# Mask of twelve key blocks in spare stack rows, both preparations rearranged, and the first expert network's output bias between the first expert's steps

### What is the reference?

```python
# layer 1, feed-forward: 15 routed experts, top 3
yexp = jnp.einsum('etf,edf->etd', a, fc2_w) + fc2_b[:, None, :]
y = jnp.einsum('etd,te->td', yexp, comb)

# layer 2, attention
q_mean = q.reshape(b, NH, nb, BS, D).mean(axis=3)
k_mean = k.reshape(b, NH, nb, BS, D).mean(axis=3)
block_scores = jnp.einsum('bhid,bhjd->bhij', q_mean, k_mean) / np.sqrt(D)
block_mask = block_scores > THRESH
full_mask = jnp.broadcast_to(block_mask[:, :, :, None, :, None], ...) | eye
scores = jnp.where(full_mask, jnp.einsum('bhid,bhjd->bhij', q, k) * SCALE, -jnp.inf)
attn = jax.nn.softmax(scores, axis=-1)
...

# layer 3, attention
q, k, v = (heads(Wq, bq), heads(Wk, bk), heads(Wv, bv))
q, k = _apply_rope(q, cos, sin), _apply_rope(k, cos, sin)
```

### What does the change do?

Attention of layer 2: stack rows 51 to 62 of each half held no data. Now the query stack holds there the mask of the first twelve blocks of keys and the key stack a one-hot row for each of those blocks. They come by 16 and 2 transfers in the preparation. The score matmul then sums the mask itself for the first 768 of 1024 keys, and the separate mask matmul stays for the last 256.

Preparations of layers 2 and 3: the three casts to bf16 of queries and keys move from VectorE and GpSimd to ScalarE; VectorE and GpSimd keep the subtractions. Query stacks are cleared ahead of time, together with the key stacks, during earlier layers. In the block of the preparation only chunks 0 and 1 are stored and a quarter of the rows is loaded; the rest is stored and loaded in the block of the attention. The value bias of layer 3 is one matmul of 512 columns for each chunk instead of four of 128.

First expert network: chunks 0 and 1 of the routing weights are turned first; the other turns and the products with the output biases come between the first expert's steps, in banks of their own.

```diff
@@ gated_experts, TensorE
-            if rows:
-                for g in range(CHUNKS):
-                    wait_from(pe, comb_copied, g - 1)
-                    for j in range(TPC):
-                        mm = pe.transpose(y_ps[g % 2][0:rows, j * P:(j + 1) * P], comb[:, g * TPC + j, 0:rows],
-                                          c.ident[:, :])
-                    mm.then_inc(comb_turned, 1)
-                pe.wait_ge(comb_copied, CHUNKS)
-                for g in range(CHUNKS):
...
-                pe.wait_ge(bias_added, CHUNKS)
...
+            for g in range(2 if rows else 0):
+                turn_comb(g)
...
+                    if rows and isinstance(e, int) and e == 0:
+                        if g in (1, 2):
+                            turn_comb(g + 1)
+                        if g:
+                            out_biases(g - 1)
+                if rows and isinstance(e, int) and e == 0:
+                    out_biases(CHUNKS - 1)
@@ narrow_clears (GpSimd, during an earlier layer)
+    queries = pieces(q_stack[:, :, :].rearrange("p n i -> p (n i)").bitcast(F32), 0.0)
...
+    return queries + keys + pieces(v[:, :], filling)
@@ narrow_prepare (layer 3), ScalarE
+            for g in range(CHUNKS + 1):
+                cast(0, g - 1, 1)
+                cast(1, g - 1, 1)
+                cast(1, g - 1, 2)
+                cast(0, g - 1, 2)
+                if g < CHUNKS:
+                    cast(0, g, 0)
+                    cast(1, g, 0)
+                    copy_v(g)
@@ narrow_prepare (layer 3), VectorE
+            for g in range(CHUNKS):
+                rope(0, g)
+                if g:
+                    second_rest(g - 1)
+                rope(1, g)
+                first_rest(g)
+            second_rest(CHUNKS - 1)
@@ blocked_prepare (layer 2), ScalarE
             for g in range(CHUNKS):
...
+                copy_full(0, g)
+                cast(0, g, 0)
+                if g:
+                    cast(1, g - 1, 2)
+                copy_full(1, g)
+                cast(1, g, 0)
...
+                cast(0, g, 1)
...
+                cast(1, g, 1)
+                cast(0, g, 2)
@@ blocked_prepare (layer 2), GpSimd
-            pool.memset(q_stack[:, :, :].rearrange("p n i -> p (n i)").bitcast(F32), 0.0).then_inc(cleared, 1)
@@ blocked_prepare (layer 2), SyncE
-            for g in range(CHUNKS):
+            def move_masks(b):
+                sp.wait_ge(mask_step, 3 * b + 2)
+                for h in range(2):
+                    for slot in range(4):
+                        first = 64 * h + NBLK * slot
+                        sp.dma_start(q_stack[mask_rows(h), b * HEADS // 2 + slot:(b + 1) * HEADS // 2:4, :],
+                                     far[first:first + MASK_ROWS, :, :].rearrange("p (f b) i -> p f (b i)", f=2)
+                                     ).then_inc(masks_moved, 16)
...
+            for g in range(2):
                 for k in range(2):
                     sp.wait_ge(split[k], 5 * g + 5)
                     store_rows(sp, scratch, parts, written, k, g)
                 if g == 1:
-                    sp.wait_ge(cleared, 3)
-                    load_rows(sp, scratch, (q_stack, k_stack), written, stacked, 0)
+                    load_rows(sp, scratch, (q_stack, k_stack), written, stacked, 0, 0)
+                    move_masks(0)
+            move_masks(1)
+            sp.wait_ge(hot_moved, 32)
+            sp.wait_ge(masks_moved, 16 * 8 * BATCH)
@@ blocked_attention, SyncE
-            load_rows(sp, scratch, (q_stack, k_stack), written, stacked, 1)
+            for g in range(2, CHUNKS):
+                for k in range(2):
+                    sp.wait_ge(split[k], 5 * g + 5)
+                    store_rows(sp, scratch, parts, written, k, g)
+            for b, part in ((0, 1), (1, 0), (1, 1)):
+                load_rows(sp, scratch, (q_stack, k_stack), written, stacked, b, part)
@@ blocked_attention, a step of the second pass
+                    inside = (2 * jj + s + 1) * P <= MASK_ROWS * BLK
                     for h in range(2):
-                        pe.matmul(out[h][:, at:at + 2 * P], k_stack[rows_of(h), gp, keys],
-                                  q_stack[rows_of(h), gp, q], start=True, stop=False)
-                    for h in range(2):
+                        mm = pe.matmul(out[h][:, at:at + 2 * P], k_stack[rows_of(h), gp, keys],
+                                       q_stack[rows_of(h), gp, q], start=True, stop=inside)
+                    for h in range(0 if inside else 2):
```

More of the change, by code:

```diff
@@ L357, in _, with turn_comb, out_biases @@
                 pe.sem_inc(first, 1)
-            if rows:
-                for g in range(CHUNKS):
-                    wait_from(pe, comb_copied, g - 1)
-                    for j in range(TPC):
-                        mm = pe.transpose(y_ps[g % 2][0:rows, j * P:(j + 1) * P], comb[:, g * TPC + j, 0:rows],
-                                          c.ident[:, :])
-                    mm.then_inc(comb_turned, 1)
-                pe.wait_ge(comb_copied, CHUNKS)
-                for g in range(CHUNKS):
[L367 to L372, removed]
-                pe.wait_ge(bias_added, CHUNKS)
+            def turn_comb(g):
+                wait_from(pe, comb_copied, (0, 0, 1, 3)[g])
+                for j in range(TPC):
+                    mm = pe.transpose(c.bank(7 if g == 1 else 6)[0:rows, j * P:(j + 1) * P], comb[:, g * TPC + j, 0:rows],
+                                      c.ident[:, :])
+                mm.then_inc(comb_turned, 1)
+            def out_biases(g):
+                pe.wait_ge(comb_copied, max(g + 1, (2, 2, 4, 4)[g]))
+                wait_from(pe, bias_added, (0, 1, 0, 2)[g])
+                for j in range(TPC):
+                    t = g * TPC + j
+                    mm = pe.matmul(c.bank(6 if g == 2 else 7)[:, j * P:(j + 1) * P], comb_t[:, t * P:(t + 1) * P],
+                                   out_bias[:, :], start=True, stop=True)
+                mm.then_inc(bias_ready, 1)
+            for g in range(2 if rows else 0):
+                turn_comb(g)
             def down(n, g, k, e):
@@ L404, in _, with copy_comb @@
         def _(act):
-            for g in range(CHUNKS if rows else 0):
+            def copy_comb(g):
                 act.wait_ge(comb_turned, g + 1)
-                act.copy(comb_t[:, g * BANK:(g + 1) * BANK], y_ps[g % 2][0:rows, :]).then_inc(comb_copied, 1)
+                act.copy(comb_t[:, g * BANK:(g + 1) * BANK], c.bank(7 if g == 1 else 6)[0:rows, :]).then_inc(comb_copied, 1)
+            for g in range(2 if rows else 0):
+                copy_comb(g)
             def part(e, k, use):
@@ L415, in part @@
                                    bias=w[k][:, 3 * P:3 * P + 1] if biased else 0.0).then_inc(gated_ready, 1)
+                    if rows and isinstance(e, int) and e == 0 and g in (1, 2):
+                        copy_comb(g + 1)
             each_part(act, part)
@@ L425, in _, with add_bias @@
         def _(dve):
-            for g in range(CHUNKS if rows else 0):
+            def add_bias(g):
                 dve.wait_ge(bias_ready, g + 1)
+                wait_from(dve, added, g + 1 if g < CHUNKS - 1 else 0)
                 x = c.x[:, g * TPC:(g + 1) * TPC, :].rearrange("p t d -> p (t d)")
-                dve.tensor_tensor(x, x, y_ps[g % 2], ALU.add).then_inc(bias_added, 1)
-            if rows:
-                dve.wait_ge(bias_added, CHUNKS)
+                dve.tensor_tensor(x, x, c.bank(6 if g == 2 else 7), ALU.add).then_inc(bias_added, 1)
             def add(n, g, e):
@@ L463, in part @@
                         add(n - 1, CHUNKS - 1, e - 1)
+                    if rows and g and isinstance(e, int) and e == 0:
+                        add_bias(g - 1)
+                if rows and isinstance(e, int) and e == 0:
+                    add_bias(CHUNKS - 1)
+                    dve.wait_ge(bias_added, CHUNKS)
             each_part(dve, part)
@@ L1398, in narrow_prepare @@
-def narrow_prepare(nc, c, w, tables, q_stack, k_stack, v, diag, stacked, parts):
-    rotated = tables is not None
+    pairs = slice(b * HEADS // 2 + 4 * part, b * HEADS // 2 + 4 * part + 4)
+    for k, stack in enumerate(stacks):
+        rows = scratch[k][:, :, b * SEQ:(b + 1) * SEQ].rearrange("(h d) r t -> (d r) h t", d=DH)
+        for h in range(2):
+            heads = rows[:, 8 * part + h:8 * part + 8:2, :]
+            for lo, hi, at in ((0, TOP_AT, 0), (TOP_AT, ROWS, TOP_AT + 3)):
+                sp.dma_start(stack[64 * h + at:64 * h + at + hi - lo, pairs, :],
+                             heads[lo:hi]).then_inc(stacked[2 * b + part], 16)
@@ L1409, in narrow_prepare, with take_rest @@
+def take_rest(eng, rest, src, part, step, at):
+    eng.wait_ge(step, at)
+    eng.tensor_tensor(rest, src, part, ALU.subtract).then_inc(step, 1)
+def narrow_prepare(nc, c, w, tables, q_stack, k_stack, v, stacked, parts):
+    cos, sin, bias, v_bias = tables
     with ExitStack() as ctx:
         def sem(what):
```

(118 more changed lines are left out.)

166 lines of the change are left out of this document (40 added, 126 removed).

### Where does the old version spend its time?

How to read it: one execution, slowest core, us unless ns; L and a number is a source line. 1 busy time by engine, 2 the same in 40 slices (tenths; PEclk the granted TensorE clock), 3 DMA queues, 4 the chain that set the end, 5 groups by cost and what they waited for, 6 DMA issues and landing times. The chain is left out here.

```text
span 2124.7 us, 43296 instructions
## 1 busy us (share of the span) xinstructions
PE 1718.8 (81%) x17411; PEld 978.7 (46%) x17411; DVE 1433.8 (67%) x2796; ACT 1034.6 (49%) x1919; POOL 166.8 (8%) x144
## 2 busy tenths in 40 slices
PE   4535679998999299965599989999686698886998
PEld 2424334444444266643144555555453344444665
DVE  5788556656664567777988877781327888844766
ACT  4323256655664222232288877878421266672221
POOL 0000001201121110022000000000015000000000
PEclk9767789999999599986599999999887699997999
DMA  1000000000000000018100000000105500000001
GB/s 40 1 0 0 29 1 1 2 1 1 1 1 1 8 13 21 19 34 213 22 2 2 2 2 2 2 2 3 38 10 126 113 3 3 3 2 12 19 19 31
DMA packets 32339, 42.87 MB, mean 20 GB/s; under 512 B 3939, under 2 KB 23798, under 8 KB 32038
## 3 DMA queue, kind: packets, MB, share of 16 engines
q1 hardware_dynamic: 32166, 40.39, 7.7%
HBM read 26.55 MB, written 13.63 MB: 19 GB/s over the span
## 5 line engine op out<-in xcount | busy, mean ns | idle before, releaser
L2580 DVE TENSOR_REDUCE blm_tops<-psum 128x16 f32<-128x1024 f32 x256 | 301.5, 1219 | 50.9 <-PE psum L2346 50.1
L2500 ACT ACTIVATE blm_e<-psum 128x512 f32<-128x512 f32 x512 | 271.2, 603 | 35.0 <-PE psum L2376 34.2
L1874 ACT ACTIVATE cau_e<-psum 128x512 f32<-128x512 f32 (+1 forms) x320 | 160.5, 555 | 105.4 <-PE psum L1787 57.2
L982 ACT ACTIVATE wide_e<-psum,wide_minus_top 128x1024 f32<-128x1024 f32 x128 | 143.2, 1119 | 135.2 <-DVE wide_minus_top L1070 135.2
L1912 DVE TENSOR_REDUCE cau_tops<-psum 128x2 f32<-128x1024 f32 (+1 forms) x192 | 174.4, 952 | 23.9 <-PE psum L1755 14.5
L1070 DVE TENSOR_REDUCE wide_minus_top<-psum 128x1 f32<-128x1024 f32 x128 | 150.8, 1220 | 54.9 <-PE psum L886 54.9
L439 DVE SCALAR_TENSOR_TENSOR x_res<-psum,moe_comb,x_res 128x128 f32<-128x128 f32 x528 | 148.6, 344 | 37.2 <-PE psum L382 36.1
L886 PE MATMUL psum<-wide_kt,wide_qt 64*128 64x512 f32 x512 | 153.6, 657 | 23.8 <-ACT wide_e L982 13.4
L382 PEld LDWEIGHTS psum<-moe_w,moe_prod 128*128 128x128 f32 x1056 | 138.4, 191 | 62.9 <-issue 62.1
L1075 DVE COPY wide_et<-psum 128x512 f32<-128x512 f32 x128 | 88.5, 691 | 91.8 <-PE psum L902 87.8
L392 PE MATMUL psum<-x_norm_t,moe_w 128*128 128x512 f32 x264 | 137.9, 605 | 9.7 <-DMA moe_w<-in_l3f_weights_dram 8.9
(11 more groups left out here) (349 smaller groups left out, 2877.9 us busy)
## 6 DMA issues: line engine op xcount, KB each, us to landing
moe_w<-in_l1f_weights_dram SPq DMA_DIRECT2D x17, 193.5 KB, 2.4
rows_blk<-blk_ut SPq DMA_DIRECT2D x8, 384.0 KB, 5.0
rows_rot<-rot_parts SPq DMA_DIRECT2D x8, 384.0 KB, 4.7
moe_w<-in_l3f_weights_dram SPq DMA_DIRECT2D x16, 192.0 KB, 2.4
rows_blk<-blk_ut SPq DMA_DIRECT2D x8, 256.0 KB, 4.8
blk_q_stack<-rows_blk SPq DMA_DIRECT2D x8, 256.0 KB, 9.0
blk_k_stack<-rows_blk SPq DMA_DIRECT2D x8, 256.0 KB, 11.6
rows_rot<-rot_parts SPq DMA_DIRECT2D x8, 256.0 KB, 4.7
```

The costliest lines, as they stand in the source:

```text
L982: act.activation(e[h][:, :, :], score_ps(T, h), ACT.Exp, bias=minus_top[:, T, h:h + 1], accum_out=l[:, T, h:h + 1]).then_inc(exp_ready, 1)
L1874: act.activation(out[:, 0:width], second_ps[(unit + h) % 3][:, 0:width], ACT.Exp, scale=SCALE).then_inc(exp_done, 1)
L2500: act.activation(out, shared("exp", n, x, h), ACT.Exp, scale=SCALE).then_inc(exp_done, 1)
L2580: dve.tensor_reduce(tops[:, 2 * p:2 * p + 2, t, lo // BLK:(lo + BANK) // BLK], src.rearrange("p h (b j) -> p h b j", j=BLK), AX.X, ALU.max ...
```

### How fast was the old version?

| what | us |
|---|---|
| time, median of 3 | 2127.16 (2125.13 to 2128.34) |
| the profiled execution's time; its span | 2126.53; 2124.7 |
| first expert network: turning of the routing weights begins at, first expert's first matmul at | 739.4, 749.1 |
| layer 2 preparation: first projection at, first matmul of the attention at | 942.3, 993.3 |
| layer 2 attention: first step of the second pass at | 1051.0 |
| 1160 to 1180 (second pass): PE, DVE, ACT busy of 20.0 | 19.47, 15.56, 14.80 |
| 1440 to 1460 (second pass, VectorE done with the maxima): PE, DVE, ACT busy of 20.0 | 17.53, 0.97, 19.16 |
| layer 3 preparation: first rotary operation of VectorE in chunks 0, 1, 2 at | 1599.5, 1610.1, 1620.4 |

### Did it help?

Run time went down by 1.2%.

The changed kernel takes 2103.06 us in the median of 4 executions (2094.43 to 2104.57); the kernel before takes 2127.43. The ratio is 0.988 with a 95% interval of 0.9856 to 0.9903, so the change saves about 24 us. The profiled execution is the fastest of the four (2094.43 us, span 2092.3, mean granted clock 0.901); the others have a clock of 0.892 to 0.897.

The account below looks back on a forecast made before the run. The prediction took TensorE and ScalarE together to set the order in layer 2's second pass. Its terms, 24 + 9 + 8 + 4 = 45 us, taken from 2127 gave 2082 us, range 2060 to 2108.

Parts of the forecast that it names:

- 24 us for the second pass: Layer 2's second attention pass: 384 dropped mask matmul pairs free 41 us of TensorE, 60% of it on the path, 24 us.
- 9 for layer 2's preparation: Layer 2's preparation: earlier clearing, casts on ScalarE and stores leaving the block, against 16 mask transfers, save 9 us.
- 8 for layer 3's: Layer 3's preparation: VectorE sets the chunk spacing of 10.3 us; without its casts 2 us a chunk, 8 us in all.
- 4 for the bias: Expert network's prelude, 9.6 us before the first expert: half the turning stays, the rest partly returns in four steps; saves 4 us.
- the prediction's 470 us for the pass: Layer 2's second pass: said to last 470 us before the change, with exponentials alone taking ScalarE 271 us.
- The part on GpSimd's clearing: Layer 2's preparation: the first VectorE cast lasts 5.12 us beside GpSimd's clearing of the query stack, which moves to an earlier layer.
- the prediction's 2 us: Layer 3's preparation: the gain for each chunk once VectorE no longer does the casts, 2 us.
- The way to the other side: Second pass and preparations: ScalarE paces the pass, each preparation grows 8 us, ending at about 2140 us; chance of slower 0.08.
- late mask transfers: Preparations: late mask transfers and six casts a chunk in ScalarE's fixed order make each preparation 8 us longer.

### Why was the prediction right in direction and 21 us too far?

**The main cause, outright.** The 24 us that the change saves come from layer 3's preparation (10.0 us), layer 2's preparation (9.3 us, measured with the mask transfers taken out: 41.69 us for 50.98) and the bias (3.0 us). The mask in the stack rows adds almost nothing: its dropped matmuls give 9.0 us (2111.33 us with them back, 2102.38 without), and the transfers that bring the mask in cost 7.4 us (2111.33 us with them, 2103.94 without). A kernel with the rearranged preparations and the bias, and without any of the mask part, takes 2103.94 us, as the whole change does. With the 9.0 - 7.4 = 1.6 us that the mask leaves, the shares make 23.9 us. The shares of layer 3's preparation and of the bias are read from the length of their stages; no run put their edits back one by one.

The prediction added up 24 us for the second pass, 9 for layer 2's preparation, 8 for layer 3's and 4 for the bias, 45 in all. Two profiles of the changed kernel, of the fastest of its eight executions (2094.43 us) and of the slowest (2105.07 us; their median is 2102.8 us), show what came of each term. The shares above are from the slower one.

**The second pass: mechanism right in part, size wrong.** The prediction said that TensorE and ScalarE set the order there together, that 384 dropped pairs of mask matmuls free 41 us of TensorE, and that 60% of it, 24 us, lies on the path. The 41 us are right: TensorE's busy time at the full clock falls by 43.3 us, from 434.33 us before to 391.00 us in a run with half of the exponentials and maxima left out. The 24 us measured 8.0 us in the slower profile (484.90 us for 492.87; the prediction's 470 us for the pass has no row) and 15.7 us in the faster (477.15 us). The rest went two ways. TensorE's gaps grew, from 58.5 us (492.87 - 434.33) to 76.2 us in the faster profile and 74.3 us in the slower one. The wait of its matmuls that grew most is for a bank that ScalarE has not emptied yet: from 1060 to 1440 the score matmuls of the pass waited 0.7 us for ScalarE's copies before, and 10.0 and 8.8 us after. Here the kernel before, then the faster and the slower profile, in us in total, times, longest us:

```profile
PE psum L2371 <- ACT blk_ut L2521: 0.7, 3, 0.3
```
```profile
PE psum L2380 <- ACT blk_ut L2530: 10.0, 30, 0.6
```
```profile
PE psum L2380 <- ACT blk_ut L2530: 8.8, 27, 0.6
```

And the remaining matmuls took longer: 400.96 us and 410.58 us of busy time for work that takes 391.00 us with the neighbours relieved. In the slower profile that is -43.3 + 15.8 (gaps) + 19.6 (longer matmuls) = -7.9 us, in the faster one -43.3 + 17.7 + 10.0 = -15.6 us.

**The clock was not in the prediction at all.** With all mask matmuls put back, every stretch of 20 us from 1060 to 1480 has the full clock, 2.4 GHz; with them dropped, the slower profile shows a mean of 0.90 to 0.97 in eleven of these stretches, which is time at 1.2 GHz mixed in, and the faster one shows 0.83 and 0.91 in two. What these stretches lack to 1 adds up to about 17 us and about 5 us, an estimate of what the clock took of the 19.6 and 10.0; what lengthened the matmuls by the rest is open. Ahead of some of these spells TensorE had waited: once 0.64 and 1.10 us within 3 us, and its next sixteen value matmuls took 1.94 us, not 1.07. But in six of the eleven stretches, and in both of the faster profile, the timeline shows no wait in the 7 us before the clock fell: there sixteen matmuls of 128x4, 1.95 us long, had ended less than 2 us before, and the sixteen value matmuls behind them took up to 1.93 us. With the mask matmuls back the same sixteen, at 1167.54 us, are followed by value matmuls of 1.07 us. So the switch shows that dropping the mask matmuls brings the lower clock in far more often (the kernel before has it in one stretch). That longer waits are the reason is not shown, and for most of these spells the timeline speaks against it. The Trainium skill, "TensorE: Matmul & The Clock Gate", section "What's actually happening", says that "the default state is throttled, and activity releases the throttle", which agrees with these traces in its direction.

**The neighbours.** The prediction named ScalarE as the other limit. With half of each exponential left out the pass falls by 12 to 20 us, with half of the maxima by 18 to 25 us, with both by 33 to 41 us, to 443.95 us, of which TensorE is busy 391.00; 10 to 20 us of that fall are its own matmuls, which took 400.96 and 410.58 us. So VectorE, which the prediction left out, counts as much as ScalarE, and neither is a single limit: each holds TensorE in other steps. What holds the remaining 53 us of gaps was not tried.

**Layer 2's preparation: a cost named and not sized.** The prediction took a gain of 9 us, with the 16 mask transfers standing against it. The gain without transfers is 9.3 us; with them it is -0.4 us. What the prediction missed is a wait and not the issuing: the second batch's mask is written to the buffer from which the first eight transfers still read. So the queue issues eight in 6.6 us, VectorE waits 8.35 us until they have landed, and the queue in turn waits 6.5 us for the second mask before it issues the other eight in 6.5 us. The transfers and the queue's own waits in the changed kernel, from 960 to 988:

```profile
964.49 6.59 SPq L2142 DMA_DIRECT2D blk_q_stack<-prep_blk_far  x8
```
```profile
977.34 6.53 SPq L2142 DMA_DIRECT2D blk_q_stack<-prep_blk_far  x8
```
```profile
SPq L2142 <- DVE blk_mask_t L2091: 6.5, 1, 6.5
...
SPq L2160 <- DMA blk_q_stack<-prep_blk_far: 1.8, 1, 1.8
```

Counted from the stage's first projection the second mask is written at 41.4 us with the transfers and at 34.2 us without, and the first attention matmul follows 10.1 and 7.5 us later. The issuing alone could not have been priced well from the page before: there 12 stores spread over 14.34 us, 1.2 us each, while four loads took 1.76 us, 0.44 us each; a mask transfer took 0.8 us.

```profile
969.86 1.76 SPq L1394 DMA_DIRECT2D blk_q_stack<-rows_blk  x4
```

The part on GpSimd's clearing was right: the first cast took 5.12 us on VectorE beside it, where later ones took 0.42, and takes 0.62 on ScalarE. In the trace before, that cast began at 944.84 and ended 0.3 us after the clearing:

```profile
942.70 6.98 POOL L2142 MEMSET blk_q_stack<- 128x8192 f32 x1
```

The Trainium skill, "SBUF — State Buffer", section "Who interferes with whom", says that when VectorE works in a mode that takes both port pairs, whoever issues first has the pair that it shares with GpSimd for the whole instruction, and the other "fully blocks (not throttle)". These two rows agree; the mode itself is not in the trace.

**Layer 3's preparation: better than said.** 8 us were expected, 2 a chunk; 10.0 to 12.0 came. VectorE's spacing fell from 10.3 to 6.7 us a chunk. In the changed kernel's timeline VectorE's first rotary operations of chunks 0 to 3, and the first attention matmul:

```profile
1576.53 0.75 DVE L1504 SCALAR_TENSOR_TENSOR prep_rot_full<-psum,rot_l3a_bias,rot_l3a_cos 128x512 f32<-128x512 f32 x1 [4.24 <-PE psum L1456]
...
1582.11 0.75 DVE L1504 SCALAR_TENSOR_TENSOR prep_rot_full<-psum,rot_l3a_bias,rot_l3a_cos 128x512 f32<-128x512 f32 x1 [0.24 <-PE psum L1456]
...
1588.82 0.75 DVE L1504 SCALAR_TENSOR_TENSOR prep_rot_full<-psum,rot_l3a_bias,rot_l3a_cos 128x512 f32<-128x512 f32 x1
...
1595.55 0.75 DVE L1504 SCALAR_TENSOR_TENSOR prep_rot_full<-psum,rot_l3a_bias,rot_l3a_cos 128x512 f32<-128x512 f32 x1
...
1610.93 0.29 PE L1708 MATMUL psum<-rot_k_stack,rot_q_stack 64*128 64x128 bf16 x2 [12.13 <-DMA rot_k_stack<-rows_rot]
```

From chunk 0 to chunk 3 that is 19.0 us where the kernel before took 31.2; about 2 us of the gain are lost behind chunk 3, and 1.8 us of the 12.0, in the faster profile only, lie ahead of chunk 0. The three casts alone took VectorE 2.2 us a chunk before (0.80, 0.71 and 0.72 in the last one), so the prediction's 2 us were right for them; what gave the rest was not tried apart. The end of the stage is now a transfer of rows, not VectorE: the first attention matmul is released by the load of the key stack.

**The bias: a little less than said.** 4 us were expected, and 3.0 to 3.5 came in the two profiles of the change (2.0 in the one without transfers): the first expert starts 7.4 us sooner, and more than half of that comes back in its four steps.

**The way to the other side** that was named, ScalarE alone pacing the second pass and each preparation growing by 8 us, did not come true: with the matmuls back the kernel is 9.0 us slower, and no preparation grew by more than half a microsecond. But its late mask transfers came: they ate the whole gain of layer 2's preparation.

### What carries over to other kernels?

Work taken off an engine that is busy 88% of a stretch is worth its time only as far as the neighbours are ready sooner too: read, per step, who waits for whom, and take the busy time of the second and third engine as seriously as that of the first. On TensorE look at the granted clock after the change as well, since here the leaner order ran in part at the lower clock and gave back part of what it saved. When data is moved into spare rows to save an operation, see first whether anything waits for the transfers or for their source buffer, and take the price of their issue from the queue's rows of the same stage, as a range only.

### What did the runs show of the hardware that was not expected?

TensorE was granted the lower clock in eleven of 21 stretches of 20 us of one pass in which its waits are at most 1.65 us each; with 768 more matmul records in the same pass it kept the full clock in all of these stretches. Before some of the falls it had waited 0.64 to 1.65 us; before others it had not waited at all, and sixteen matmuls of 128x4 had ended less than 2 us before. The kernel before shows one such fall too, in the stretch from 1460 to 1480 (0.91), right behind the same sixteen. The executions of one program differ in this: the eight of the changed kernel have mean clocks from 0.892 to 0.901, and the one with the highest is the fastest by 4.9 us (2094.43 us against 2099.28 us, with 0.898, for the next).
